# The place of the value bias's gather in the DMA queue of an attention and mixture-of-experts kernel

### What is the reference?

```python
# x: (4, 1024, 256); 8 heads of 64
x = L0_attn_x
h = layernorm(x)
q = h @ Wq + bq;  k = h @ Wk + bk;  v = h @ Wv + bv
attn = softmax((q * k).sum(-1) * scale, over the heads)
state_t = decay * state_(t-1) + (1 - decay) * attn_t * v_t
out = (q * states + sigmoid(q * aug)) @ Wo + bo
x = x + layernorm(layernorm(out) * ln_scale + ln_bias)
# sandwich FFN on layernorm(x): 16 slot queries attend to the 1024 rows
# (slot_query @ d_Wq + d_bq, keys h @ d_Wk + d_bk), then per slot
# o + (silu(h @ W1 + b1) * silu(h @ Wg + bg)) @ W2 + b2, F = 1024,
# and the rows attend to the 16 slots; x = x + layernorm(that)
```

### What does the change do?

The issue of the gather moves from between the third and the fourth quarter of x to behind `d_wkt`, ahead of the LayerNorm scale and bias. The fourth quarter of x, the two bias rows, the output weights and both folded matrices are issued ahead of it. Nothing else changes.

```diff
@@ -350,14 +350,14 @@
             sp.dma_start(cst[:, P:NCOLS], a["cst"][:, P:NCOLS]).then_inc(cst_in, 16)
             w_load(2)
             x_load(2)
-            sp.dma_start(bias_rows[:, 0:INNER].rearrange("p (c n) -> p c n", c=CH),
-                         a["cst"][:, COLS["bv"][0]:COLS["bv"][0] + CH].rearrange("p c -> c p").unsqueeze(0),
-                         allow_slow_non_contiguous=True).then_inc(bv_in, 16)
             x_load(3)
             sp.dma_start(two_rows, a["bias_rows"].rearrange("p (i n) -> p i n", i=2)).then_inc(rows_in, 16)
             sp.dma_start(wo, a["wo"]).then_inc(wo_in, 16)
             sp.dma_start(dwq, a["d_wq"]).then_inc(fold_in, 16)
             sp.dma_start(dwkt, a["d_wkt"]).then_inc(fold_in, 16)
+            sp.dma_start(bias_rows[:, 0:INNER].rearrange("p (c n) -> p c n", c=CH),
+                         a["cst"][:, COLS["bv"][0]:COLS["bv"][0] + CH].rearrange("p c -> c p").unsqueeze(0),
+                         allow_slow_non_contiguous=True).then_inc(bv_in, 16)
             sp.dma_start(lnsb, a["lnsb"]).then_inc(lnsb_in, 16)
             sp.dma_start(d_wv, a["d_wv"]).then_inc(dw_in, 16)
             sp.dma_start(d_wo, a["d_wo"]).then_inc(dw_in, 16)
```

### What did one profiled run look like?

How to read it: one execution, slowest core, us unless ns; L and a number is a source line. 1 busy time by engine, 2 the same in 40 slices (tenths; PEclk the granted TensorE clock), 3 DMA queues, 4 the chain that set the end, 5 groups by cost and what they waited for, 6 DMA issues and landing times.

```text
span 222.4 us, 3528 instructions; the slowest of 8 cores (217.3 to 222.4 us)
## 1 busy us (share of the span) xinstructions
PE 188.3 (85%) x1339; PEld 133.9 (60%) x1339; DVE 100.8 (45%) x263; ACT 65.8 (30%) x156; POOL 55.9 (25%) x86
## 2 busy tenths in 40 slices
PE   0588899999999999698899999965878399699992
PEld 0477788868888887476763436321852086466881
DVE  4394724657769988855153511220170031000743
ACT  2368361137242244874101250200133000000132
POOL 0165445066516475770100000000010000000123
PEclk9999969999999999999999999996599969999999
DMA  5949999960392099999967999999999999990002
GB/s 112 287 126 267 305 332 337 352 251 4 109 355 102 7 317 286 319 330 362 343 265 212 295 309 329 351 342 354 345 327 324 352 352 334 362 354 29 0 0 96
DMA packets 11449, 56.92 MB, mean 256 GB/s; under 512 B 1686, under 2 KB 3480, under 8 KB 5416
## 3 DMA queue, kind: packets, MB, share of 16 engines
q1 hardware_dynamic: 11432, 56.70, 76.8%
HBM read 56.17 MB, written 0.52 MB: 255 GB/s over the span
## 4 chain that ended last, share of the span: by engine, by line
PE 32%; DMA 30%; DVE 10%; issue 9%; POOL 8%; SPq 7%; ACT 2%; POOLq 0%; DVEq 0%; ACTq 0%
DMA slots<-in_experts 27%; PE bank L1310 4%; PE bank L1377 4%; SPq L340 4%; PE bank L1412 3%; PE bank L1229 3%; DMA wo<-in_wo 3%; POOL q L458 3%; PE bank L1186 2%; POOL small L424 2%; DVE q L827 2%; PE bank L1195 2%; SPq L343 1%; PE bank L1144 1%; PE bank L1478 1%
## 5 line engine op out<-in xcount | busy, mean ns | idle before, releaser
L1144 PE MATMUL bank<-wx 128*128 128x512 f32 (+1 forms) x114 | 26.2, 378 | 0.4 <-DVE wx L776 0.4
L1144 PEld LDWEIGHTS bank<-wx 128*128 128x128 f32 x114 | 19.3, 196 | 4.2 <-DVE wx L776 0.9
L1310 PE MATMUL bank<-cst 128*128 128x128 f32 x143 | 19.5, 278 | 0.5 <-DVE small L1039 0.5
L424 POOL TENSOR_TENSOR small<-small 128x2 f32<-128x2 f32 (+1 forms) x19 | 12.7, 668 | 26.8 <-DVE small L764 14.8
L1310 PEld LDWEIGHTS bank<-cst 128*128 128x128 f32 x143 | 16.0, 144 | 4.4 <-issue 4.2
L1377 PE MATMUL bank<-slots,hcur 128*32 128x512 f32 x144 | 16.3, 594 | 0.1
L1229 PE MATMUL bank<-wo,q 128*128 128x256 f32 x64 | 16.0, 382 | 0.2 <-DVE q L827 0.2
L1412 PE MATMUL bank<-slots,at 128*32 128x256 f32 x160 | 11.8, 410 | 5.1 <-DMA slots<-in_experts 5.1
L1013 DVE COPY g_sb<-bank 128x512 f32<-128x512 f32 x4 | 2.8, 692 | 28.2 <-PE bank L1377 28.2
L1039 DVE TENSOR_TENSOR small<-small,bank 128x8 f32<-128x8 f32 x4 | 0.7, 163 | 31.7 <-PE bank L1420 31.7
L447 POOL TENSOR_TENSOR kq<-q,kq 128x512 f32<-128x512 f32 x8 | 10.2, 1276 | 14.6 <-ACT kq L550 11.6
(11 more groups left out here) (247 smaller groups left out, 360.1 us busy)
## 6 DMA issues: line engine op xcount, KB each, us to landing
slots<-in_experts SPq DMA_DIRECT2D x27, 1024.0 KB, 20.8
over_wx<-in_experts SPq DMA_DIRECT2D x10, 1024.0 KB, 23.2
over_kq<-in_experts SPq DMA_DIRECT2D x2, 1024.0 KB, 26.2
over_val<-in_experts SPq DMA_DIRECT2D x2, 1024.0 KB, 27.6
over_st<-in_experts SPq DMA_DIRECT2D x2, 1024.0 KB, 26.8
over_th<-in_experts SPq DMA_DIRECT2D x2, 1024.0 KB, 28.2
over_q<-in_experts SPq DMA_DIRECT2D x2, 1024.0 KB, 25.3
slots<-in_wqkv SPq DMA_DIRECT2D x3, 512.0 KB, 8.2
```

Source lines behind the costliest of these rows:

```text
L424: return nc.gpsimd.tensor_tensor(to, of, minus_half[:, 0:to.shape[1]], ALU.pow)
L1144: ins = nc.tensor.matmul(dst, wt[:, k, cols], r[:, k], start=n == 0, stop=n == 3 * KC - 1)
L1310: nc.tensor.transpose(bank[to][:, 0:P], ident, ident)
```

### How long did it take before?

| | |
|---|---|
| time, median of 3 runs | 224.14 us (223.52 to 227.95) |
| profiled execution, span of the slowest core | 222.4 us (cores 217.3 to 222.4) |
| TensorE matmul busy | 188.3 us, 85% |
| VectorE, ScalarE, GpSimd busy | 100.8, 65.8, 55.9 us |
| read from memory by one core | 56.17 MB |
| chain that ended last, by engine | PE 32%, DMA 30%, DVE 10%, issue 9%, POOL 8%, SP's queue 7% |
| granted TensorE clock, 40 slices | 0.9 or more, but 0.6 in the sixth (27.8 to 33.4 us) and 0.6 and 0.5 at 167 to 178 us |

### What happened to the run time?

New time over old: 0.9897, so faster.

The kernel after took 221.7 us (median of 4 runs, 221.2 to 221.79), the kernel before in the same comparison 224.71 us. The ratio is 0.9897, interval 0.985 to 0.9944: about 2.3 us less. The profiled execution after has a span of 219.9 us on its slowest core, which is core 4 here and was core 3 before; the other cores lie between 216.4 and 218.5 us.

The account below looks back on a forecast made before the run. TensorE was taken to set the pace where the change acts. Its two waits, 1.15 us, plus a third of an uncertain 1.4 us clock term gave 224.1 - 1.6 = 222.5 us, range 220.9 to 224.3 us.

Parts of the forecast that it names:

- TensorE sets the pace, and what it waits for is on the path: From 16 to 44 us TensorE waits only twice, 0.57 and 0.58 us; the gain should reach the end.
- The hold-up costs the four transfers some 6 us: Output weights, x's last quarter and both folded matrices start some 6 us late; the issue behind the gather takes 6.64 us.
- Two waits, together 1.15 us: TensorE's waits at the folds: 0.57 us for the second folded matrix, 0.58 us for VectorE; both counted as gain.
- The fall of the clock behind the folds might not come, weighed by a third of 1.4 us: Six projection matmuls behind the folds took 2.91 us, later 1.53 us; without the waits the clock drop may not come.
- The folded matrices' lateness is a wait of its own: TensorE waits 0.57 us for the second folded matrix, which is also late, apart from its wait for VectorE.
- The experts' first transfer keeps its place: In the transfer queue, the experts' first transfer is not delayed, since the sum of the issues ahead of it stays.
- The row lands long before ScalarE reads it: The gathered row would land near 17 us, while ScalarE reads it at about 28 us.
- the feared stand of ScalarE: Gather lands only at about 33 us, ScalarE stands about 4.5 us before the row's copy: 228.6 us; over 2% slower, 0.03.

Follow-up runs that it names:

- run 16: Not the name of a run: the words say that TensorE on core 4, in the kernel after, had just executed 16 matmuls of two columns.

### Why was the prediction right, and where its terms were off?

It forecast 222.5 us, a gain of 1.6 us; measured were 221.7 us and, by the ratio 0.9897, a gain of about 2.3 us (1.3 to 3.4 us by its interval, so the forecast gain lies inside). The direction and the mechanism held.

The main cause: in the kernel before, the gather of the value bias's row holds the issue of the next transfer for 5.4 to 7.4 us, and behind it stood the output weights and the folded matrices, for which TensorE waited, once directly and once through VectorE. With the gather behind them both TensorE waits (0.57 and 0.58 us on the slowest core) were zero on all cores. Three measurements carry this. With the same number of bytes loaded as one contiguous row at the old place, the issue behind took 0.40 to 0.79 us, both waits were gone too, and two executions took 221.06 and 222.82 us. With x's last quarter and the output weights ahead of the gather and the folded matrices behind it, the ratio to the kernel before was 0.9862 (0.9776 to 0.9948), no less than the change's. With the output weights behind the gather and the folded matrices ahead, it was 1.0209.

- *TensorE sets the pace, and what it waits for is on the path.* Right. From the first value projection to the load that waits for the experts' input it is 82.0 us before and after, on each core whose clock doesn't fall between, so a gain ahead of it goes through whole. The restart of the experts' stream moved with it, from 75.51 to 72.98 us, as forecast. Over all eight cores the value projection began at 31.8 us on average before and at 29.9 us after.
- *The hold-up costs the four transfers some 6 us.* Right for their issue, too large for their landing. The output weights were issued 7.3 us earlier on the slowest core, but landed only 2.0 us earlier and the second folded matrix 1.5 us (medians over the cores), since in both kernels the transfers ahead of them had to land first. The forecast's sum was made of the waits and not of the 6 us, so this did not harm it; with a second gather behind the first, where 6.6 us more were expected, the same transfers landed 1.9 us later and the ratio was 1.0132.
- *Two waits, together 1.15 us.* The mechanism was right, the term too small. From the start of the 30 projection matmuls ahead of the folds to the value projection it is 14.66 to 14.69 us after on seven cores (core 5 ran them partly at a low clock, 0.61 at 12 to 16 us). Before, it was 15.5 to 15.6 us on cores 0, 2 and 5, 16.3 us on 1, 6 and 7, 17.7 us on 4, whose clock also fell (0.60 at 24 to 28 us), and 17.9 us on the slowest. On that core 5.73 against 5.01 us up to the first fold and 4.46 against 3.64 us from there to the second make 1.54 us: each wait took 0.15 to 0.24 us more than its idle time in the row, in part since the matmuls right behind it are slower (1.06 against 0.96 us, 1.16 against 1.06 us).
- *The fall of the clock behind the folds might not come, weighed by a third of 1.4 us.* Mis-sized. It was treated as chance, but it hangs on the waits. In the kernel before, the slowest core spent 7.72 us instead of 6.02 us between the second fold and the value projection, 1.70 us, with the granted clock at 0.50 (1.2 GHz instead of 2.4 GHz) between 29 and 32 us. After, no core had this fall. With ten unused transposes in the longer wait of the variant with the output weights behind the gather, the cores with a fall went from five to none and the ratio from 1.0209 to 1.0075. A part was given back: after, cores 0 and 4 had one fall at 56 to 64 us, 1.5 us on core 4, which is why core 4 ends last. The sum for the slowest cores is 1.54 + 1.70 - 1.51 = 1.73 us, and the slowest core after also began the 30 matmuls 0.79 us earlier (15.40 against 16.19 us), together 2.52 us of the 2.5 us between the spans. Whether this earlier start is the change's doing is open: over the cores it lies between 14.4 and 16.2 us before and between 14.1 and 15.8 us after. Neither the 1.51 us nor the 0.79 us stood in the forecast's sum, and both are from one profile of each kernel, so that the number came this near is in part luck.
- *The folded matrices' lateness is a wait of its own.* Only half right. With the folded matrices behind the gather and the output weights ahead of it, `d_wkt` was issued at 16.31 us instead of 14.77 us and still came in time. The likely reason is that before, the last quarter of x and the output weights moved just ahead of it; that is not tested by itself. Of the output weights and the folded matrices it is the output weights' place that matters more (ratio 1.0209 with them behind the gather, 0.9862 with the matrices behind).
- *The experts' first transfer keeps its place.* Wrong by 1.5 us (18.01 to 19.50 us), as the hold-up was longer at the new place (9.01 us). It cost nothing that shows: these first pieces are used at about 113 us, and with the contiguous row the stream began at 12.07 us, without a further gain.
- *The row lands long before ScalarE reads it.* The trace has no landing for the row, but ScalarE copied it at 25.96 us on the slowest core and waited for no transfer, so the feared stand of ScalarE, and with it 228.6 us, did not come.

The Trainium skill, "DMA: Bandwidth & Descriptors", section "Why small descriptors are slow (HBM only)", says that small pieces of a transfer pay fixed overheads besides their bytes: about 3 cycles for each packet and 32 bytes of descriptor metadata for each operation. The trace agrees in direction: 512 elements of four bytes held the next issue for 5.4 to 9.9 us, the same 2 KB as one row for 0.40 to 0.79 us. Most of that time, though, is by the landings time that the transfers ahead still needed; a second gather right behind the first held the next issue for 1.0 to 1.8 us.

### What carries over to other kernels?

A transfer of many single elements belongs behind everything that an in-order engine needs soon, or should be laid out as one row; its price is paid by the transfer behind it, so look at the long issue in SyncE's timeline and at the line before it. Price it by when the transfers behind land, not by the long issue: here 6 to 7 us of issue were 1.5 to 2 us of landing. When TensorE's waits are priced, look at the clock rows right behind them: here 0.6 to 3.5 us of waiting brought a half clock on some cores, which cost one of them 1.70 us on top, and the slowest core sets the time. Before work is reordered on the engine that waits, see what stands next behind it: putting the mean of the output weights later made the kernel 2.7% slower.

### What was not expected of the hardware?

The hold-up behind a gather doesn't add up. Two gathers in a row held the issues for 6.71 + 1.83 us, one for 6.64 us. It lasts until the transfers ahead have nearly landed: in all seven kernels with a gather it ended 0.1 to 1.8 us before that, on each of 56 cores traced, and moving the gather behind 1.25 MB more moved the end from 13.2 to 18.4 us (medians). By which part of the chip the next issue is held, no run shows.

A filled wait is cheaper than an empty one. Ten unused transposes, 1.25 us of them in the row, took the ratio from 1.0209 to 1.0075. Not every wait brings a fall: with the output weights behind the gather, cores 1 and 5 waited 1.4 us and kept the clock, and cores 0 and 4 after the change lost it at 56 to 64 us. On core 4 TensorE had stood only 0.18 us there, but had just run 16 matmuls of two columns; such small matmuls stand behind the folds too, in every kernel here. What decides it on a given core stays open.

With VectorE's order changed, one 128x128 product on VectorE took 2.44 us (core 0, from 21.34 us) instead of 0.29 us while GpSimd's subtraction of the value weights (L440, from 21.22 us, 2.41 us) ran; on six of that kernel's cores the product took 1.4 to 2.4 us, in every other trace 0.29 us. The Trainium skill, "SBUF — State Buffer", section "SBUF: two separate sides", says that a VectorE operation with two SBUF inputs and a GpSimd operation that reads SBUF take a shared port in turn, each for its whole length. The trace agrees: the product ended at 23.78 us, just behind GpSimd's end at 23.63 us, and by the same 0.15 us on all six cores.
